# Causal self-attention of a decoder layer: score blocks packed into full PSUM banks, masks gathered, weighing in one group

## The diff under test

First scores are written in 10 units instead of 16 blocks. A unit is a full or nearly full PSUM bank (512 columns: 128 + 384, 512, or 256 + 256), and its bank is handed on once for the whole unit; VectorE still takes one maximum for each block. Four banks rotate, and the transposed maxima and the transposed outputs go through the same four (the outputs had a bank of their own). Second scores keep 11 units: the four heads' diagonal blocks of a key block are gathered in one unit, with one mask matmul of 512 columns, and the units right of the diagonal have no mask matmul (4 mask matmuls a step instead of 11). The weighing of a step is four key blocks in one uninterrupted stretch on TensorE, and reads the values where they lie, without VectorE's copy into a buffer. GpSimd quantises in parts of 512 columns instead of 2048.

```diff
--- before.py
+++ after.py
@@ -398,11 +398,8 @@
...
     STEPS = BATCH * GROUPS
-    BANKS = 3
+    BANKS1, BANKS2 = 4, 3
...
-        junk = m.sb("junk", [P, UNROLL, SEQ], BF16)
-        vs = m.sb("vs", [P, 2, TPB, 2 * HDIM])
+        junk = m.sb("junk", [P, 2 * UNROLL, SEQ], BF16)
         osb = m.sb("osb", [P, 2, SEQ]); rec = m.sb("rec", [P, 2, TPB, GSZ]); o = m.sb("o", [P, UNROLL, TPB, GSZ * HDIM])
-        CH = 2048
+        CH, PART = 2048, 512
         wst = m.sb("wst", [P, 2, CH])
-        p1 = [m.ps(f"p1{k}", [P, SEQ]) for k in range(BANKS)]
-        p2 = [m.ps(f"p2{k}", [P, SEQ]) for k in range(BANKS)]
-        pv = m.ps("pv", [P, SEQ]); pt = m.ps("pt", [P, TPB, GSZ, 2 * HDIM])
+        p1 = [m.ps(f"p1{k}", [P, SEQ]) for k in range(BANKS1)]
+        p2 = [m.ps(f"p2{k}", [P, SEQ]) for k in range(BANKS2)]
+        pv = m.ps("pv", [P, SEQ])
 
...
+        UNITS = []
+        for j in range(0, GSZ, 2):
+            UNITS += [((j, 0, 0), (j, 2, P)), ((j, 3, 0),), ((j, 1, 0), (j + 1, 1, 2 * P)), ((j + 1, 0, 0), (j + 1, 2, P)), ((j + 1, 3, 0),)]
+        NU = len(UNITS)
+        OUT, TURN = "out", "turn"
+        ORDER = [0, 1, OUT, 2, TURN] + list(range(3, NU))
+
+        USE = {}
+        for i in range(LAST):
+            for k in ORDER:
+                if 0 <= i - (4 if k == OUT else 1 if k == TURN else 0) < STEPS:
+                    USE[i, k] = len(USE)
+
+        def p1_bank(i, k):
+            return p1[USE[i, k] % BANKS1]
+
+        EXPS = []
+        for kb in range(TPB):
+            EXPS.append((kb, 0, GSZ, 0, P))
+            rest = width[kb] - P
+            if rest:
+                EXPS += [(kb, j, SEQ // rest, P, rest) for j in range(0, GSZ, SEQ // rest)]
         EXPS_OF = [sum(e[0] <= kb for e in EXPS) for kb in range(TPB)]
+        NE = len(EXPS)
...
+            def quantise(t):
+
+                c, part = divmod(t, PARTS)
+                if part == 0:
+                    if c + 1 < 3 * LOADS:
+                        load(c + 1)
+                    pool.wait_ge(wst_in[c % 2], 16 * (c // 2 + 1))
+                w = c // LOADS
+                raw = wst[:, c % 2, PART * part:PART * (part + 1)]
+                start = CH * (c % LOADS) + PART * part
+                out = weights[w][1][:].rearrange("p k n -> p (k n)")[:, start:start + PART]
+                nc.gpsimd.tensor_scalar(raw, raw, keep["winv"][:, w:w + 1], MAGIC, ALU.mult, ALU.add).then_inc(wq1, 1)
+                pool.wait_ge(wq1, t + 1)
+                nc.gpsimd.tensor_scalar(out, raw, MAGIC, None, ALU.subtract).then_inc(wq2, 1)
+                pool.wait_ge(wq2, t + 1)
+                nc.gpsimd.tensor_scalar(out, out, 1.0, -1.0, ALU.min, ALU.max)
+
+            pool.wait_ge(stacks_in[0], 16 * STACK_LOADS)
+            load(0)
+            for t in range(3 * LOADS * PARTS):
+                quantise(t)
...
                 def exponential(n):
-                    if not live(i2, STEPS):
+                    if not 0 <= j < STEPS:
                         return
-                    kb, j0, nj = EXPS[n]
-                    w = width[kb]
-                    if n == 0 and due(i2 - 1):
-                        act.wait_ge(weighted, i2 - 1)
-                    act.wait_ge(scores, len(EXPS) * i2 + n + 1)
-                    nc.scalar.activation(pblock(s2 % 2, kb)[:, j0:j0 + nj, :],
-                                         p2[(len(EXPS) * s2 + n) % BANKS][:, 0:nj * w].rearrange("p (j c) -> p j c", j=nj),
+                    kb, j0, nj, c, w = EXPS[n]
+                    if n == 0 and due(j - 1):
+                        act.wait_ge(weighted, j - 1)
+                    act.wait_ge(scores, NE * j + n + 1)
+                    nc.scalar.activation(pblock(j % 2, kb)[:, j0:j0 + nj, c:c + w],
+                                         p2[(NE * j + n) % BANKS2][:, 0:nj * w].rearrange("p (j c) -> p j c", j=nj),
                                          ACT.Exp, scale=float(HDIM) ** -0.5).then_inc(exps, 1)
 
-                for n in range(8):
+                for n in range(5):
                     exponential(n)
-                if live(i3, STEPS):
-                    act.wait_ge(weighted, i3 + 1)
-                    if due(i3 - 1):
-                        act.wait_ge(o_turned, i3 - 1)
-                    nc.scalar.activation(osb[:, s3 % 2, :], pv[:], ACT.Copy).then_inc(osb_full, 1)
-                for n in range(8, len(EXPS)):
+                if 0 <= j3 < STEPS:
+                    act.wait_ge(weighted, j3 + 1)
+                    if due(j3 - 1):
+                        act.wait_ge(p1_full, USE[j3 + 2, OUT] + 1)
+                    nc.scalar.activation(osb[:, j3 % 2, :], pv[:], ACT.Copy).then_inc(osb_full, 1)
+                for n in range(5, NE):
                     exponential(n)
...
-                    if block == 13 and live(i2, STEPS):
-                        if due(i2 - 1):
-                            dve.wait_ge(weighted, i2 - 1)
-                        nc.vector.tensor_scalar(vs[:, s2 % 2, :, :], keep["v"][:, bass.ds(GROUPS * s2 + r2, 1), :, :].rearrange("p o t d -> p (o t) d"),
-                                                1.0, None, ALU.mult).then_inc(v_slot, 1)
-            rounds(dve, STEPS // UNROLL, body, peel=2)
+            for i in range(LAST):
+                for k in ORDER:
+                    if (i, k) not in USE:
+                        continue
+                    bank = p1_bank(i, k)
+                    dve.wait_ge(p1_full, USE[i, k] + 1)
+                    if k == OUT:
+                        j = i - 4
+                        turned = bank[:].rearrange("p (t j d) -> p t j d", t=TPB, j=GSZ)
+                        nc.vector.reciprocal(rec[:, j % 2, :, :], turned[:, :, :, HDIM]).then_inc(rec_done, 1)
+                        dve.wait_ge(rec_done, j + 1)
+                        if due(16 * (j // UNROLL)):
+                            dve.wait_ge(o_out[j % UNROLL], 16 * (j // UNROLL))
+                        nc.vector.tensor_tensor(o[:, j % UNROLL, :, :].rearrange("p t (j d) -> p t j d", j=GSZ), turned[:, :, :, 0:HDIM],
+                                                rec[:, j % 2, :, :].unsqueeze(3).broadcast_to([P, TPB, GSZ, HDIM]),
+                                                ALU.mult).then_inc(p1_used, 1)
+                    elif k == TURN:
+                        j = i - 1
+                        maxima = bank[0:BLOCKS, 0:P]
+                        if due(32 * (j // UNROLL)):
+                            dve.wait_ge(m_in[j % UNROLL], 32 * (j // UNROLL))
+                        nc.vector.tensor_scalar(mrow[:, j % UNROLL, 0, :], maxima, -1.0, None, ALU.mult).then_inc(m_high, 1)
+                        dve.wait_ge(m_high, j + 1)
+                        nc.vector.scalar_tensor_tensor(out=mrow[:, j % UNROLL, 1, :], in0=maxima, scalar=-1.0, in1=mrow[:, j % UNROLL, 0, :],
+                                                       op0=ALU.mult, op1=ALU.subtract).then_inc(p1_used, 1)
+                    else:
+                        for n, (j, qt, c) in enumerate(UNITS[k]):
+                            w, col = (qt + 1) * P, TPB * j + qt
+                            dve.sem_inc(keep["dve_passed"], 1)
+                            best = nc.vector.tensor_tensor_reduce(out=junk[:, 2 * ((NU * i + k) % BANKS1) + n, 0:w], in0=bank[:, c:c + w],
+                                                                  in1=keep["mask_qk"][:, SEQ - w:], scale=1.0, scalar=LOWEST,
+                                                                  op0=ALU.add, op1=ALU.max, accum_out=mx[:, i % 2, col:col + 1])
+                        best.then_inc(p1_used, 1)
...
+                def bank_free(k):
+                    if due(USE[i, k] - BANKS1 + 1):
+                        pe.wait_ge(p1_used, USE[i, k] - BANKS1 + 1)
+
+                def first_scores(k):
+
+                    if not i < STEPS:
                         return
-                    j, qt = divmod(block, TPB)
-                    w, k = (qt + 1) * P, use_of(block)
-                    if block == 0:
-                        pe.wait_ge(stacks_in[u], 16 * STACK_LOADS * (q + 1))
-                    if due(p1_released(i, u, k)):
-                        pe.wait_ge(p1_used, p1_released(i, u, k))
-                    nc.tensor.matmul(p1_bank(u, k)[:, 0:w], qs[0:STACK, u, j, qt * P:(qt + 1) * P], ks[0:STACK, u, 0:w],
-                                     start=True, stop=True).then_inc(p1_full, 1)
+                    s = i % UNROLL
+                    if k == 0:
+                        pe.wait_ge(stacks_in[s], 16 * STACK_LOADS * (i // UNROLL + 1))
+                    bank_free(k)
+                    for j, qt, c in UNITS[k]:
+                        w = (qt + 1) * P
+                        last = nc.tensor.matmul(p1_bank(i, k)[:, c:c + w], qs[0:STACK, s, j, qt * P:(qt + 1) * P], ks[0:STACK, s, 0:w],
+                                                start=True, stop=True)
+                    last.then_inc(p1_full, 1)
 
```

(167 more changed lines are left out.)

48 lines of the change are left out of this document (removed).

## The program it belongs to

```python
def _L0_attn_ref(x, Wq, Wk, Wv, Wo):
    H, G = (32, 8); GS = H // G; HD = D // H
    q = (x @ Wq.T).reshape(b, s, G, GS, HD)
    k = (x @ Wk.T).reshape(b, s, G, HD)
    v = (x @ Wv.T).reshape(b, s, G, HD)
    scores = jnp.einsum('bqgjd,bkgd->bgjqk', q, k) / np.sqrt(HD).astype(np.float32)
    qpos = jnp.arange(s)
    mask = qpos[:, None] < qpos[None, :]
    scores = jnp.where(mask, -jnp.inf, scores)
    w = jax.nn.softmax(scores, axis=-1)
    ctx = jnp.einsum('bgjqk,bkgd->bqgjd', w, v).reshape(b, s, D)
    return ctx @ Wo.T
...
wq = jnp.clip(jnp.round(w / scale), -1.0, 1.0)   # quantised feed-forward weights
...
x = x + _L0_attn_ref(_layernorm(x, axis=-1), L0_attn_Wq, L0_attn_Wk, L0_attn_Wv, L0_attn_Wo)
```

## Baseline

| | us |
|---|---|
| time, median of 3 executions | 940.01 (938.67 to 940.32) |
| the profiled execution's own time | 940.92 |
| its span | 939.1 |
| PE (TensorE matmul) busy | 817.6 (87%) |
| DVE (VectorE) busy | 719.0 (77%) |
| ACT (ScalarE) busy | 458.8 (49%) |
| POOL (GpSimd) busy | 388.2 (41%) |

### Its profile

The page is one execution under the profiler, slowest core; times in us unless marked ns, Lnnn a source line. Parts: engine busy times, 40 slices in busy tenths (PEclk is TensorE's granted clock), DMA queues, the critical chain, the costliest instruction groups (busy, mean ns, idle before and its releaser), DMA issues. The chain is left out here.

```text
span 939.1 us, 15123 instructions
## 1 busy us (share of the span) xinstructions
PE 817.6 (87%) x4738; PEld 417.5 (44%) x4786; DVE 719.0 (77%) x2014; ACT 458.8 (49%) x791; POOL 388.2 (41%) x304
## 2 busy tenths in 40 slices
PE   2999488989999999996886589999998568999997
PEld 2888234444444444443765344433443123444443
DVE  7544499878888888880677689989998368999894
ACT  2566046655666666664222444545454135445542
POOL 1456398979200000000122366667666423334331
PEclk9999679999999999998999699999999879999999
DMA  7886645454232322212699355555554214644643
GB/s 271 322 283 247 193 134 151 147 156 145 55 82 56 79 60 75 62 40 77 229 314 322 124 162 159 173 161 154 161 156 112 76 37 100 122 110 102 123 108 89
DMA packets 137103, 134.51 MB, mean 143 GB/s; under 512 B 87232, under 2 KB 99136, under 8 KB 133952
## 3 DMA queue, kind: packets, MB, share of 16 engines
q1 hardware_dynamic: 111488, 104.18, 37.9%
q10 hardware_dynamic: 23808, 16.78, 6.4%
q0 software_dynamic: 1728, 12.58, 4.0%
HBM read 89.65 MB, written 33.03 MB: 131 GB/s over the span
## 5 line engine op out<-in xcount | busy, mean ns | idle before, releaser
L578 DVE CUSTOM_DVE_ANT_0 b_junk<-b_p,mask_qk 128x128 bf16<-128x128 f32 (+3 forms) x512 | 233.2, 489 | 48.2 <-PE b_p L634 46.6
L538 ACT ACTIVATE b_probs<-b_p 128x512 f32<-128x512 f32 (+1 forms) x352 | 184.6, 558 | 113.7 <-PE b_p L658 112.5
L634 PE MATMUL b_p<-b_ks,b_qs 96*128 96x128 bf16 (+3 forms) x512 | 158.9, 317 | 22.3 <-DMA b_ks<-k_parts 11.3
L656 PE MATMUL b_p<-b_qs,b_ks 98*128 98x512 bf16 (+1 forms) x352 | 129.1, 369 | 2.5 <-DMA b_qs<-b_mrow 1.4
L1005 ACT ACTIVATE d_probs<-d_p 128x512 f32<-128x512 f32 x128 | 74.4, 595 | 106.6 <-PE d_p L1111 106.6
L764 POOL TENSOR_SCALAR c_veps<-c_mv 128x1 f32<-128x1 f32 x16 | 6.9, 432 | 256.7 <-DVE c_mv L813 256.7
L634 PEld LDWEIGHTS b_p<-b_ks,b_qs 96*128 96x128 bf16 x512 | 50.3, 99 | 124.0 <-DVE b_mx L578 77.6
L673 PE MATMUL b_pv<-b_probs,b_vs 128*32 128x192 f32 (+3 forms) x1280 | 102.8, 397 | 0.0
L978 POOL TENSOR_TENSOR d_halves<-d_probs 128x1024 f32<-128x1024 f32 x32 | 76.3, 2384 | 54.2 <-ACT d_probs L1005 54.0
L1029 DVE TENSOR_REDUCE d_mx<-d_p 128x1 f32<-128x512 f32 x128 | 83.7, 670 | 19.2 <-PE d_p L1094 17.5
L1375 PE MATMUL e_pg<-wg,e_xt 128*128 128x512 bf16 x250 | 66.1, 384 | 19.1 <-DMA e_xt<-e_xq 18.8
(11 more groups left out here) (142 smaller groups left out, 1532.2 us busy)
## 6 DMA issues: line engine op xcount, KB each, us to landing
k<-in_ctx SPq DMA_DIRECT2D x64, 128.0 KB, 2.7
qh<-x_normed_high SPq DMA_DIRECT2D x64, 128.0 KB, 2.8
q_parts<-a_parts SPq DMA_DIRECT2D x16, 384.0 KB, 3.3
b_qs<-q_parts SPq DMA_DIRECT2D x32, 192.0 KB, 3.4
a_x<-in_x SPq DMA_DIRECT2D x4, 1024.0 KB, 5.5
a_wst<-in_w_gate SPq DMA_DIRECT2D x4, 1024.0 KB, 6.5
a_wst<-in_w_up SPq DMA_DIRECT2D x4, 1024.0 KB, 8.0
a_wst<-in_w_down SPq DMA_DIRECT2D x4, 1024.0 KB, 8.6
```

The lines of the kernel that those rows point to most:

```text
L538: nc.scalar.activation(pblock(s2 % 2, kb)[:, j0:j0 + nj, :], p2[(len(EXPS) * s2 + n) % BANKS][:, 0:nj * w].rearrange("p (j c) -> p j c", j ...
L578: nc.vector.tensor_tensor_reduce(out=junk[:, block % UNROLL, 0:w], in0=p1_bank(u, k)[:, 0:w], in1=keep["mask_qk"][:, SEQ - w:], scale=1.0, ...
L634: nc.tensor.matmul(p1_bank(u, k)[:, 0:w], qs[0:STACK, u, j, qt * P:(qt + 1) * P], ks[0:STACK, u, 0:w], start=True, stop=True).then_inc(p1_ ...
L656: nc.tensor.matmul(bank, ks[0:STACK + 2, s2, kb * P:(kb + 1) * P], qs[0:STACK + 2, s2, j0:j0 + nj, kb * P:], start=True, stop=False)
```

## On the chip

Run time went down by 3.5%.

| | before | after |
|---|---|---|
| time, median, us | 939.99 (938.67 to 940.32) | 908.03 (906.05 to 909.51) |
| ratio of after to before, 95% interval | | 0.9645 (0.9609 to 0.968) |
| span of the profiled execution, us | 939.1 | 904.2 |

What follows compares the result with a forecast made beforehand. The prediction took TensorE and VectorE together to bound self-attention. Saving the copy (0.475 us) and borders (some 0.5 us), it took 0.9 us off each of 32 steps, about 30 us: 910 us, range 894 to 932.

Steps and rivals of the forecast that it cites:

- The main cause: Self-attention: TensorE and VectorE bound its 9.4 us step together; the change makes it 8.5 us.
- packed banks would carry VectorE through one long stretch: Self-attention's weighing: four full banks hold more work ahead, so VectorE should keep running through the long stretch.
- The borders of the weighing: TensorE in self-attention: 0.1 to 0.15 us lost at each float32 to bf16 border; four fewer give some 0.5 us.
- The copy of the values: VectorE in self-attention: its copy of the values, 0.475 us a step on the path, goes.
- VectorE's floor: Self-attention: VectorE's 8.2 us busy a step less the 0.475 us copy, 7.7 us, not expected to be fully reached.
- GpSimd's program: GpSimd's quantising: its smaller parts end off the path; no time was given to them.
- the 0.9 us a step that were forecast: Self-attention: each step falls to 8.5 us, 0.9 less, over 32 steps about 30 us.
- The risk that was named: Self-attention: transposed maxima land late, stalling TensorE at each first second score; 9.8 us a step, 953 us; slower had 0.10.

## Afterwards

### Why the prediction was right in its time, and wrong in terms of its sum

The prediction was 910 us, from a step of self-attention shortened from 9.4 to 8.5 us; 908.03 us were measured, with an undisturbed step of 8.73 us where it had been 9.48. (A step is the time between two equal events in self-attention, undisturbed where nothing but the repeating pattern shows.) Point by point:

**The main cause.** Self-attention is bound by TensorE and VectorE together, and the change gains because two of its parts act at once. One weighing stretch in place of five groups frees 0.92 us of TensorE's time a step: 0.23 us are lost at each group, and there are four groups fewer. But the stretch occupies TensorE for 2.3 us, in which VectorE gets no new scores; four banks of 512 columns hold most of the work that it needs meanwhile. The undisturbed step shows the two together:

| order of work and banks for first scores | step, us |
|---|---|
| weighing spread, single blocks in three banks (before) | 9.48 |
| weighing spread, packed in four banks | 9.43 |
| one stretch, single blocks in three banks (in the kernel before) | 10.10 |
| one stretch, single blocks in four banks | 9.55 |
| one stretch, packed in three banks | 9.41 |
| one stretch, packed in four banks (after) | 8.73 |

Either part alone gives the undisturbed step next to nothing or makes it longer. The rows that don't name the kernel before are the changed kernel with that one part taken back. In the timed runs, the changed kernel with the weighing spread again had a ratio of 0.985 to the kernel before, with single blocks 0.988 and with three banks 0.983, against 0.9645 with all; the kernel before with only the stretch was slower, 1.017. The 1.2 to 1.7% that the first three keep come mostly from more even steps and an earlier start, told below. So the reasoning, that packed banks would carry VectorE through one long stretch, was right.

**The borders of the weighing: right mechanism, too small.** The prediction estimated, from no row, 0.1 to 0.15 us for each border between weighing and scores, 0.5 us for four. Each group costs 0.23 us, four of them 0.92. The trace of before already held the figure: its groups of 512 and of 192 columns took 1.10 and 0.55 us of TensorE's time. Not all of the 0.92 us reaches the step: putting the groups back costs 0.70 us a step. In the changed kernel VectorE still waits 0.92 us behind each stretch, and TensorE's weight loads wait about 0.45 us twice ahead of it for a bank.

**The copy of the values: wrong.** The prediction counted 0.475 us a step on the path, the mean of VectorE's copy of the values, and set VectorE's floor, the busy time that no step can go below, at 8.2 less that, 7.7. With the copy alone taken away the undisturbed step stayed at 9.48 us. The failing step was reading a mean as the price of a step: the median copy took 0.22 us, and five of 32 took 1.3 to 3.6 us, each ending just behind a GpSimd instruction of up to 5.4 us. Even the 0.22 us were not on the path of an undisturbed step. In the kernel before, the copy's removal was worth 8 us (ratio 0.9916) all the same, nearly all of it in the stretch in which GpSimd quantises. That VectorE is busy about 7.7 us a step in the changed kernel (104.7 of 118 us) meets the named floor by luck: with the copy alone taken away it was busy about 8.1 (100.6 of 118 us), and why the rest went is open.

**GpSimd's program: wrong.** The prediction said that its smaller parts end off the path, and gave the new program no time in the sum. With its old program put back, the changed kernel lost 8 us (ratio 0.973). The old program fetches two 1 MB parts at once where the weight changes; 4 KB rows of maxima that TensorE needs then landed in 7.1 us in place of 2.7, TensorE stood for 2.8 us, and behind that its granted clock was 0.50 for 2 us. In the new program the next load crosses from weight to weight, one about every 12.4 us. Two things changed there, the spacing of the loads and the size of the instructions; the DMA waits point to the loads, but they weren't run apart. These 8 us and the 8 us of the copy don't add up: with GpSimd's old program and no copy the changed kernel has 11.4 us of excess in 28 steps, nearly the 12.2 of before, and the kernel before without the copy has 5.6.

**How the sum came out.** By the profiled executions, 34.9 us apart, 0.75 us in 28 undisturbed steps are 21.0 us, less than the 0.9 us a step that were forecast. More even steps gave 9.4 us, which the prediction had not counted. Of the 7.0 us by which the first weighed output came earlier, 2.2 are only its earlier place in the round and return at the end: with the weighing spread again the changed kernel was 4.8 us ahead at this point and its end took 18.0 us, as before. These 4.8 us lie in the first rounds, in which the granted clock is 0.50 until about 120 us and TensorE waits for VectorE to free a bank (its weight loads waited 17.5 us for maxima from 106 to 140 us before, and 7.7 after). With packed units in three banks the first output came 5.9 us earlier than before, with single blocks in four 6.2; which part of the change gives the early start is not shown. So that 908 came so close to 910 is partly luck: a term that was too large, the copy, and one that was too small, the borders, stood beside gains that weren't forecast.

**The risk that was named didn't come.** The prediction feared that the transposed maxima, behind full banks, would land late. From 200 to 370 us TensorE's weight loads waited 0.2 us in all for the rows of maxima.

### What to carry to other kernels

When one engine is to work in one long uninterrupted stretch, the buffers to its partner must hold the partner's work for that stretch; try both changes together, as each alone may look useless. Before a mean duration goes into a sum, look at the median and the longest: a few very long ones may point to another engine as the cause, and may all lie in another stretch. A bulk load that is far from the critical path may still delay a small transfer that is on it, so try spreading such loads evenly.

### What the runs showed of the hardware

Moving between float32 matmuls on 128*32 tiles and bf16 matmuls on 96*128 or 98*128 cost 0.23 us there and back at the full clock, for groups of 192, 512 and 1280 columns a head alike; the columns took 1.68 ns each. Five of VectorE's 32 copies from SBUF to SBUF took 1.35 to 3.62 us in place of 0.22, and each ended 0.06 to 0.08 us behind a GpSimd instruction. While two 1 MB loads were under way, two transfers of 4 KB took 7.1 us to land in place of 2.7. After 2.8 us without a matmul, TensorE's granted clock was 0.50 from 207 to 209 us.

Adding the mask in four matmuls of 512 columns in place of eleven smaller ones was not run by itself; with the weighing spread, mask gathering, packing, the fourth bank and the missing copy together gave only 0.05 us a step. What the gathered masks are worth beside the one stretch is not shown.
